# A second filler matmul and another PSUM layout in a streamed attention loop

## The chip, the cores and the metric

The kernel runs on the 8 cores of one Trainium2 chip, each core working on its own batch element with no exchange between cores. The metric is the device time of the slowest core in microseconds (us).

## What is computed

The reference takes x of 8 batch elements, 4096 positions and 1024 channels through a 16-head attention with a residual and a layer norm, then through two layers of windowed attention with a gated feed-forward block, and a last layer norm. Only the first part bears on the change:

```python
def _L0_attn_ref(x, Wq, bq, Wk, bk, Wv, bv, Wo, bo):
    H = 16; B, L, D = x.shape                     # 8, 4096, 1024
    scale = 1.0 / jnp.sqrt(D)
    Q = (x @ Wq + bq) * scale
    K = (x @ Wk + bk) * scale
    V = x @ Wv + bv
    Qr = jnp.transpose(Q.reshape(B * H, 64, L), (0, 2, 1))
    Kr = K.reshape(B * H, 64, L)
    w = softmax(jnp.matmul(Qr, Kr))               # 4096 x 4096 for each head
    a = jnp.matmul(w, transpose(V.reshape(B * H, 64, L), (0, 2, 1))).reshape(B, L, D)
    return a @ Wo + bo
x = _layernorm(x + _L0_attn_ref(x, ...))
```

The reference's reshape makes a head out of 256 positions, all channels of them, so one head's 4096 rows come from 256 columns of the transposed input.

## The kernel before

One program runs three stages one after the other: the first attention (here "the first stage"), and two layers of windowed attention and feed-forward. A helper records every operation with the resources that it reads and writes, and turns them into semaphore waits: each engine has one counter, and an operation waits until the other engines' counters have reached the last operation that it depends on. A wait that an earlier operation of the same engine has already had is dropped. TensorE does not wait for itself; it works in program order. PSUM resources are whole banks of 512 columns (`psb`), eight of them in a tensor `PS` of 4096 columns.

The first stage goes over eight pairs of heads. For each pair a front part makes Q, K and V (`s1_qkv_groups`, `s1_vt_groups`) and, interleaved, the output product of the pair before (`s1_wo_groups`); then comes the layer norm of the pair before (`s1_ln`), whose eight output DMAs stand on ScalarE's queue; then the attention (`s1_attention`).

The attention of a pair has eight blocks (`qb`) of 512 query rows, and each block has 32 iterations (`kc`) of 128 key rows:

- `emit_S` (line 510) issues a filler matmul tagged "S1 warm" (L514): 512 columns of WQ against 128 columns of WQ, written into the S buffer and overwritten at once. Its result is not read. Then two S matmuls (L524), one for each head, on 64 rows of the array each, which run side by side. Then one exponential on ScalarE over both heads, 128x1024 (L529), into one of two tiles P2.
- `emit_PV` (line 532) issues eight matmuls (L544), four for each head, that multiply a P tile with V and a column of ones and add into 260 columns of one bank for each head.
- `emit_tail` (line 548) ends a block: for each head a reciprocal on VectorE (L555), four scalings (L560), four transposes on TensorE (L568) into the same bank, and a copy to SBUF (L572).

The S buffers are two banks each. Before the change there are three, `c0 = 1024 * (1 + kc % 3)`, banks 2 to 7; the two sums stand in banks 0 and 1. TensorE's order is written out by hand: S(kc) is issued ahead of PV(kc-1), and the tail of a block is put into the next one, behind S(1) and ahead of PV(0):

```python
for kc in range(32):
    emit_S(kc, qb)
    if kc == 1 and state["pend"] is not None:
        emit_tail(state["pend"])
        state["pend"] = None
    if kc > 0:
        emit_PV(kc - 1)
emit_PV(31)
```

Per core this makes 8 x 8 x 32 = 2048 iterations and 64 tails. The layer norm of this stage uses PSUM columns 2048 to 3071 (banks 4 and 5), read last by the copies of L392 and L398.

Of the kernel before, what the change touches and what calls it, by code (L numbers as in the profile page):

```python
# [22 lines left out]
class Prog:  # L23
# [9 lines left out]
    def op(self, eng, emit, r=(), w=(), dma=False, tag=""):  # L33
        deps = list(self._take_fence(eng))
        for res in r:
            p = self.last_w.get(res)
            if p is not None:
                deps.append(p)
        for res in w:
            p = self.last_w.get(res)  # L40
            if p is not None:
                deps.append(p)
            deps.extend(self.readers.get(res, ()))
        if dma:
            self.dseq[eng] += 1
            point = ("d", eng, self.dseq[eng])
        else:
            self.cseq[eng] += 1
            point = ("c", eng, self.cseq[eng])
        for res in w:  # L50
            self.last_w[res] = point
            self.readers[res] = []
        for res in r:
            self.readers.setdefault(res, []).append(point)
        best = {}
        for (k, e, s) in deps:
            if best.get((k, e), -1) < s:
                best[(k, e)] = s
        deps = [(k, e, s) for (k, e), s in best.items()]
        self.items.append((eng, emit, deps, point, dma, tag))  # L60
        return point
# [86 lines left out]
def psb(c0, c1):  # L148
    return [f"psbank{i}" for i in range(c0 // 512, (c1 + 511) // 512)]


def build_nc(debug=False):
    nc = bass.Bass("TRN2", target_bir_lowering=False)
    P = Prog(nc)
    op = P.op
# [27 lines left out]
    PS = nc.alloc_psum_tensor("PS", [128, 4096], F32)  # L183
# [32 lines left out]
    def nxt(name, shape, dt, at=None):  # L216
        offi = cur[0] if at is None else at
        t = nc.alloc_sbuf_tensor_at(name, list(shape), dt, offset=offi)
        if at is None:
            nb = shape[1] * (2 if dt == BF16 else 4)  # L220
            cur[0] = offi + (nb + 31) // 32 * 32
        return t

    WQ = nxt("WQ", (128, 8 * D), BF16)
# [277 lines left out]
    def s1_attention(cp):  # L502
        qv = QV[cp % 2]
        kv = KV[cp % 2]
        vvt = VVT[cp % 2]
        rQ = f"QV{cp % 2}"
        rK = f"KV{cp % 2}"
        rVV = f"VVT{cp % 2}"

        def emit_S(kc, qb):  # L510
            c0 = 1024 * (1 + kc % 3)
            rS = psb(c0, c0 + 1024)
            op("tensor",
               lambda h, o2=PS[:, c0:c0 + 512]: h.matmul(  # L514
                   o2, WQ[:, 0:128], WQ[:, 0:512], start=True, stop=True),
               r=["WQ"], w=psb(c0, c0 + 512), tag="S1 warm")
            for g in range(2):
                gb = 64 * g
                lhs = kv[gb:gb + 64, kc * 128:kc * 128 + 128]
                rhs = qv[gb:gb + 64, qb * 512:qb * 512 + 512]  # L520
                o_ = PS[:, c0 + g * 512:c0 + g * 512 + 512]
                op("tensor",
                   lambda h, o2=o_, l_=lhs, r_=rhs, gb=gb:
                   h.matmul(o2, l_, r_, start=True, stop=True,  # L524
                            tile_position=(gb, 0)),
                   r=[rK, rQ], w=psb(c0 + g * 512, c0 + g * 512 + 512),
                   tag="S1 S")
            op("scalar",
               lambda h, d=P2[kc % 2], s=PS[:, c0:c0 + 1024]: h.activation(  # L529
                   d[:], s, AF.Exp, scale=1.0 / 1024.0),  # L530
               r=rS, w=[f"P2{kc % 2}"], tag="S1 exp")

        def emit_PV(kc):
            p2 = P2[kc % 2]
            rP = f"P2{kc % 2}"
            for g in range(2):
                ab = 512 * g
                for qs in range(4):
                    lhs = p2[:, g * 512 + qs * 128:g * 512 + qs * 128 + 128]
                    rhs = vvt[:, g * 2080 + kc * 65:g * 2080 + kc * 65 + 65]  # L540
                    op("tensor",
                       lambda h, l_=lhs, r_=rhs, ab=ab, qs=qs,
                              st=(kc == 0 and qs == 0), sp=(kc == 31 and qs == 3):
                       h.matmul(PS[:, ab + qs * 65:ab + qs * 65 + 65], l_, r_,  # L544
                                start=st, stop=sp),
                       r=[rP, rVV], w=psb(ab, ab + 260), tag="S1 PV")

        def emit_tail(qb):
            for g in range(2):
                ab = 512 * g  # L550
                gb = 64 * g
                rA = psb(ab, ab + 260)
                rc = PS[:, ab:ab + 260].rearrange(
                    "p (q e) -> p q e", e=65)[:, :, 64:65]
                op("vector", lambda h, rc=rc, g=g: h.reciprocal(  # L555
                    NMX[:, 8 + 4 * g:12 + 4 * g].rearrange(
                        "p (q e) -> p q e", e=1), rc),
                   r=rA, w=[f"NMXt{g}"], tag="S1 arcp")
                for qs in range(4):
                    op("vector", lambda h, qs=qs, ab=ab, g=g: h.tensor_scalar(  # L560
                        ATOK[:, qs * 64:qs * 64 + 64],
                        PS[:, ab + qs * 65:ab + qs * 65 + 64],
                        NMX[:, 8 + 4 * g + qs:9 + 4 * g + qs], None, ALU.mult),
                       r=rA + [f"NMXt{g}"], w=["ATOK"], tag="S1 anrm")
                for qs in range(4):
                    pt = PSH[0:64, 2 * ab + qs * 128:2 * ab + qs * 128 + 128]
                    op("tensor", lambda h, o2=pt, qs=qs:
                       h.transpose(o2, ATOK[:, qs * 64:qs * 64 + 64], IDBF[:]),  # L568
                       r=["ATOK", "IDBF"], w=rA, tag="S1 atr")
                src = PSH[0:64, 2 * ab:2 * ab + 512]  # L570
                op("vector",
                   lambda h, s2=src, gb=gb, qb=qb: h.tensor_copy(  # L572
                       ANB[cp % 2][gb:gb + 64, qb * 512:qb * 512 + 512], s2),
                   r=rA, w=[f"ANB{cp % 2}"], tag="S1 aev")

        state = {"pend": None}
        blocks = []
        for qb in range(8):
            def blk(qb=qb):
# [8 lines that stand above are left out]
                state["pend"] = qb  # L588
            blocks.append(blk)
        blocks.append(lambda: emit_tail(state["pend"]))  # L590
        return blocks

# [681 lines left out]
    for c in range(8):  # L1274
# [5 lines left out]
            w=["XF1"], tag="FL load1")  # L1280
        dma("sync", XF2[:].rearrange("p (m t) -> p m t", t=512), s2,
            w=["XF2"], tag="FL load2")
        op("vector", lambda h: h.tensor_tensor(XF1[:], XF1[:], XF2[:], ALU.add),
           r=["XF1", "XF2"], w=["XF1"], tag="FL add")
# [101 lines left out]
```

## Time and profile before

| | |
|---|---|
| median of 2 runs | 11377.36 us (11355.67 and 11399.05) |
| the profiled execution | 11405.63 us |
| span of its slowest core (core 2) | 11404.1 us |
| spans of the other cores | 11341.1 to 11373.9 us |
| TensorE busy on core 2 | 6855.3 us, 60% |
| ScalarE busy | 3235.1 us, 28% |
| VectorE busy | 3137.2 us, 28% |

The table says how long the engines worked, not which of them set the end; for that the chain of waits and the order of the instructions in time are read. Busy time of TensorE counts pipelined matmuls whose ends are modelled. About a fifth of the records of the filler's matmuls are missing from the trace (1632 of 2048), their weight loads are all there. PEclk in a row is the mean granted clock of TensorE as a share of 2.4 GHz, so 0.5 is 1.2 GHz.

### The profile page before, as it was taken

How to read it: one execution, taken by the hardware profiler on the slowest of the kernel's cores; microseconds unless marked ns; L12 is line 12 of the kernel's file. 1: busy time of each engine (PE TensorE's matmuls, PEld its weight loads, DVE VectorE, ACT ScalarE, POOL GpSimd, SP SyncE). 2: the span in 40 equal slices, each digit the busy share in tenths (PEclk: the TensorE clock that was granted, in tenths of full speed). 3: DMA queues.
4: the chain of work that ended last, by engine and by line, in shares of the span. 5: the costliest groups of instructions: out<-in, count | busy, mean ns of one | idle time of the engine just before them, and what ended most of it. 6: DMA issues, size and time to landing. Idle time of an engine off the chain costs nothing.

```text
span 11404.1 us, 154880 instructions; the slowest of 8 cores (11341.1 to 11404.1 us)
## 1 busy us (share of the span) xinstructions
PE 6855.3 (60%) x54762; PEld 3965.7 (35%) x55296; DVE 3137.2 (28%) x7206; ACT 3235.1 (28%) x4193; POOL 924.4 (8%) x1822
## 2 busy tenths in 40 slices
PE   5766767667676444444426888844444442888852
PEld 2333333333333112222215666622222222666630
DVE  1212022120220233333312333323333331333334
ACT  3564744647446211111111111111112110111100
POOL 0000000000000021121100000012111110000000
PEclk9988989889888755555558878865555556888865
DMA  2000000000000200000131000010100003000013
GB/s 46 16 9 23 1 23 16 9 23 1 23 9 9 60 23 23 23 23 23 37 70 25 23 24 28 21 50 23 40 28 23 23 28 73 24 23 31 23 70 114
DMA packets 195804, 337.51 MB, mean 30 GB/s; under 512 B 15504, under 2 KB 81040, under 8 KB 191972
## 3 DMA queue, kind: packets, MB, share of 16 engines
q1 hardware_dynamic: 105416, 176.47, 5.0%
q0 software_dynamic: 15904, 50.40, 2.6%
q10 hardware_dynamic: 73728, 100.70, 2.4%
q8 instruction: 458, 7.50, 0.3%
q14 instruction: 298, 2.44, 0.1%
HBM read 277.24 MB, written 100.66 MB: 33 GB/s over the span
## 4 chain that ended last, share of the span: by engine, by line
PE 45%; DVE 19%; ACT 12%; DMA 10%; issue 9%; POOL 2%; another core or an unknown queue 1%; DVEq 1%; ACTq 0%; POOLq 0%; SPq 0%
ACT P L529 9%; PE PS L1206 6%; PE PS L1211 5%; PE PS L1243 5%; PE PS L544 5%; PE PS L780 4%; PE PS L524 4%; DVE NMX L947 3%; PE PS L937 2%; PE PS L441 2%; DVE PTB L984 2%; ACT PB L956 2%; PE PS L514 2%; PE PS L995 2%; DMA W2S<-w 1%
## 5 line engine op out<-in xcount | busy, mean ns | idle before, releaser
L529 ACT ACTIVATE P<-PS 128x1024 bf16<-128x1024 f32 x2048 | 2047.4, 1023 | 882.8 <-PE PS L544 443.1
L1206 PE MATMUL PS<-H2B,W1S 128*128 128x256 bf16 x5632 | 1303.1, 281 | 52.0 <-DVE H2B L1184 27.0
L1211 PE MATMUL PS<-H2B,W1S 128*128 128x256 bf16 x5632 | 1301.6, 281 | 0.0
L544 PE MATMUL PS<-VVT,P 128*128 128x65 bf16 x16384 | 883.0, 198 | 638.8 <-ACT P L529 585.6
L544 PEld LDWEIGHTS PS<-VVT,P 128*128 128x128 bf16 x16384 | 669.5, 100 | 1200.9 <-issue 1198.1
L956 ACT ACTIVATE PB<-PS,NMX,INB 128x640 bf16<-128x640 f32 (+4 forms) x512 | 435.7, 851 | 1793.4 <-DVE NMX L951 1416.9
L1243 PE MATMUL PS<-ACTB,W2S 128*128 128x256 bf16 (+1 forms) x5632 | 816.3, 309 | 189.4 <-DVE X3T L1248 186.5
L524 PE MATMUL PS<-QV,KV 64*128 64x512 bf16 x4096 | 844.2, 409 | 72.5 <-issue 20.0
L937 PE MATMUL PS<-KT,QT 64*128 64x128 bf16 x2400 | 309.5, 280 | 942.1 <-ACT PB L956 940.6
L1243 PEld LDWEIGHTS PS<-ACTB,W2S 128*128 128x128 bf16 (+1 forms) x5632 | 593.6, 109 | 426.1 <-issue 283.1
L947 DVE TENSOR_REDUCE NMX<-PS 128x1 f32<-128x640 f32 (+4 forms) x512 | 399.7, 781 | 1156.1 <-PE PS L940 706.5
L555 DVE RECIPROCAL NMX<-PS 128x4 f32<-128x4 f32 x128 | 22.2, 173 | 2401.7 <-PE PS L544 2401.7
L514 PE MATMUL PS<-WQ 128*128 128x512 bf16 x1632 | 660.0, 404 | 0.0
L780 PE MATMUL PS<-WQKV,HT 128*128 128x512 bf16 x1464 | 523.5, 526 | 180.0 <-POOL HT L767 165.7
L1206 PEld LDWEIGHTS PS<-H2B,W1S 128*128 128x128 bf16 x5632 | 567.2, 101 | 153.0 <-issue 72.7
L1222 DVE SCALAR_TENSOR_TENSOR ACTB<-PS,B1A,GTMP 128x256 bf16<-128x256 f32 x704 | 340.3, 483 | 1017.6 <-PE PS L1206 566.6
L1211 PEld LDWEIGHTS PS<-H2B,W1S 128*128 128x128 bf16 x5632 | 567.4, 101 | 86.1 <-issue 4.2
L1215 ACT ACTIVATE GTMP<-PS,B1G 128x256 f32<-128x256 f32 x704 | 333.6, 474 | 916.9 <-PE PS L1206 783.7
L995 PE MATMUL PS<-VRING,PTB 128*128 128x65 bf16 x2400 | 211.9, 236 | 630.1 <-DVE PTB L984 578.8
L937 PEld LDWEIGHTS PS<-KT,QT 64*128 64x128 bf16 x2400 | 193.9, 119 | 1058.6 <-issue 1045.1
L995 PEld LDWEIGHTS PS<-VRING,PTB 128*128 128x128 bf16 x2400 | 144.0, 119 | 744.6 <-issue 744.6
L524 PEld LDWEIGHTS PS<-QV,KV 64*128 64x128 bf16 x4096 | 198.2, 93 | 536.4 <-issue 536.4
(162 smaller groups left out, 7386.3 us busy)
## 6 DMA issues: line engine op xcount, KB each, us to landing
W1S<-w POOLq DMA_DIRECT2D x2, 10920.0 KB, 71.8
XCs<-xT SPq DMA_DIRECT2D x8, 2048.0 KB
XRs<-xT SPq DMA_DIRECT2D x64, 256.0 KB
xA<-X1Ts ACTq DMA_DIRECT2D x64, 256.0 KB, 2.0
XR<-xA SPq DMA_DIRECT2D x64, 256.0 KB
xB<-X2T ACTq DMA_DIRECT2D x64, 256.0 KB, 3.0
xC<-X3T ACTq DMA_DIRECT2D x128, 128.0 KB, 1.7
XR<-xC SPq DMA_DIRECT2D x64, 256.0 KB
```

The source lines that it names most:

```text
L514: lambda h, o2=PS[:, c0:c0 + 512]: h.matmul(o2, WQ[:, 0:128], WQ[:, 0:512], start=True, stop=True),
L524: h.matmul(o2, l_, r_, start=True, stop=True, tile_position=(gb, 0)),
L529: lambda h, d=P2[kc % 2], s=PS[:, c0:c0 + 1024]: h.activation(d[:], s, AF.Exp, scale=1.0 / 1024.0),
L544: h.matmul(PS[:, ab + qs * 65:ab + qs * 65 + 65], l_, r_, start=st, stop=sp),
L780: h.matmul(o_, l_, r_, start=st, stop=sp),
L937: h.matmul(o2, l_, r_, start=True, stop=sp),
L947: op("vector", lambda h, s2=spsum, nb=nb, g=g: h.reduce_max(NMX[:, g:g + 1], s2[:, 0:nb * 128], axis=AX.X, negate=True), r=rS, w=[f"NMXr{g ...
L956: g32=g32: h.activation(d[:, 0:nb * 128], s2[:, 0:nb * 128], AF.Exp, bias=NMX[:, 2 + g:3 + g], scale=inb[:, g32:g32 + 1]),
L995: h.matmul(o2, d[:, jj * 128:jj * 128 + 128], r_, start=st, stop=sp),
L1206: h.matmul(pa[0:M, :], l_, r_, start=st, stop=sp),
L1211: h.matmul(pg[0:M, :], l_, r_, start=st, stop=sp),
L1243: h.matmul(pw, l_, r_, start=st, stop=sp),
```

## The change

Three edits in `s1_attention`. `emit_S` issues a second filler matmul, into the other half of its S buffer, with the same 128 columns of weights and the next 512 columns of WQ. The S buffers become two instead of three: columns 2048 to 3071 and 3072 to 4095. The two sums move from banks 0 and 1 to banks 1 and 3; the tail follows them. Nothing else differs.

```diff
         def emit_S(kc, qb):
-            c0 = 1024 * (1 + kc % 3)
+            c0 = 2048 + (kc % 2) * 1024
             rS = psb(c0, c0 + 1024)
             op("tensor",
                lambda h, o2=PS[:, c0:c0 + 512]: h.matmul(
                    o2, WQ[:, 0:128], WQ[:, 0:512], start=True, stop=True),
                r=["WQ"], w=psb(c0, c0 + 512), tag="S1 warm")
+            op("tensor",
+               lambda h, o2=PS[:, c0 + 512:c0 + 1024]: h.matmul(
+                   o2, WQ[:, 0:128], WQ[:, 512:1024], start=True, stop=True),
+               r=["WQ"], w=psb(c0 + 512, c0 + 1024), tag="S1 warm")
...
         def emit_PV(kc):
...
             for g in range(2):
-                ab = 512 * g
+                ab = 512 + 1024 * g
...
         def emit_tail(qb):
             for g in range(2):
-                ab = 512 * g
+                ab = 512 + 1024 * g
```

## Rows read from the trace of the kernel before

**Rows 1.** By stretch: length; busy PE, PEld, DVE, ACT, POOL; PEclk, DMA share, GB/s.
```profile
0.00:3797.00 3797.00, 2655.51 (x26512) 1257.07 (x26956) 664.38 (x1584) 2057.49 (x2063) 88.23 (x140) 0.89 0.06 16
3797.00:11404.00 7607.00, 4199.77 (x28250) 2708.63 (x28340) 2472.80 (x5623) 1177.63 (x2130) 836.18 (x1682) 0.66 0.13 37
```

**Rows 2.** Chain of waits, 0 to 3797 us, share of the chain by line.
```profile
by line: ACT P L529 26.6%; PE PS L544 13.8%; PE PS L524 10.7%; issue 9.7%; PE PS L441 5.9%; PE PS L514 5.5%; DVE ATOK L560 4.0%; PE PS L490 3.1%; PE PS L623 2.9%; DMA xA<-X1Ts 2.6%; DVE UNS L601 2.3%; PE PS L568 1.6%; DVE ANB L572 1.4%; PE 
```

**Rows 3.** Instructions of lines L529 and L514: count, duration min/median/max in ns.
```profile
L529 ACT ACTIVATE P<-PS x2048: 1017/1024/1026, 136.3 to 3789.6; 128x1024 bf16<-128x1024 f32 x187
...
L514 PE MATMUL PS<-WQ x1632: 377/379/618, 134.8 to 3788.7; 128*128 128x512 bf16 x182
```

**Rows 4.** Chain of waits in order of time: start us, us, what; one round.
```profile
2062.80 1.03 ACT P L529
2063.83 0.14 issue
2063.97 0.41 PE PS L544 x8
2064.37 0.21 PE PS L514
2064.59 0.32 PE PS L524 x2
2064.91 0.17 PE PS L544 x2
2065.09 1.03 ACT P L529
```

**Rows 5.** Timeline, one loop row, then tails: start us, us, engine, line, idle before.
```profile
2064.88 0.40 PE L544 MATMUL PS<-VVT,P 128*128 128x65 bf16 x8
...
2068.56 0.41 PE L544 MATMUL PS<-VVT,P 128*128 128x65 bf16 x8 [0.98 <-ACT P L529]
...
2069.76 0.39 PE L524 MATMUL PS<-QV,KV 64*128 64x512 bf16 x2
...
2070.85 0.38 PE L568 MATMUL PS<-IDBF,ATOK 128*64 128x128 bf16 x4 [0.70 <-DVE ATOK L560]
...
2073.56 0.61 PE L568 MATMUL PS<-IDBF,ATOK 128*64 128x128 bf16 x4 [2.33 <-DVE ATOK L560]
...
2074.10 0.40 PE L544 MATMUL PS<-VVT,P 128*128 128x65 bf16 x4
...
2116.46 0.38 PE L568 MATMUL PS<-IDBF,ATOK 128*64 128x128 bf16 x4 [2.33 <-DVE ATOK L560]
```

**Rows 6.** Timeline after a tail: two exponentials in a row.
```profile
2077.89 1.02 ACT L529 ACTIVATE P<-PS 128x1024 bf16<-128x1024 f32 x1 [0.50 <-PE PS L544]
...
2079.41 2.06 ACT L529 ACTIVATE P<-PS 128x1024 bf16<-128x1024 f32 x2 [0.49 <-PE PS L544]
```

**Rows 7.** Busy time by stretch, columns as in rows 1: seven blocks with their tails.
```profile
1126.00:1424.00 298.00, 221.83 (x2469) 106.29 (x2514) 22.09 (x79) 221.64 (x222) 0.00 (x0) 0.93 0.01 1
...
3017.00:3318.00 301.00, 223.22 (x2469) 106.92 (x2514) 23.14 (x82) 223.32 (x222) 0.00 (x0) 0.92 0.01 1
```

**Rows 8.** Timeline, 512-column matmuls back to back: at 2.4 GHz, at 1.2 GHz.
```profile
976.04 1.90 PE L623 MATMUL PS<-UNS,WOA 128*128 128x512 bf16 x8
...
497.73 3.19 PE L623 MATMUL PS<-UNS,WOA 128*128 128x512 bf16 x7 [12.74 <-DVE UNS L601]
```

**Rows 9.** Timeline at the start of an attention: the layer norm's last copy, first exponentials.
```profile
1053.84 0.69 DVE L398 COPY RSB<-PS 128x512 f32<-128x512 f32 x1 [3.01 <-PE PS L394]
...
1082.60 1.94 ACT L529 ACTIVATE P<-PS 128x1024 bf16<-128x1024 f32 x2 [31.16 <-DVE X1Ts L642]
```

**Rows 10.** Core 0: busy time of a stretch (columns as in rows 1), exponentials in it.
```profile
1666.00:1699.00 33.00, 26.60 (x279) 11.71 (x279) 2.11 (x8) 26.19 (x26) 0.00 (x0) 0.81 0.00 1
...
1684.38 2.03 ACT L529 ACTIVATE P<-PS 128x1024 bf16<-128x1024 f32 x2 [0.39 <-PE PS L544]
1686.80 2.03 ACT L529 ACTIVATE P<-PS 128x1024 bf16<-128x1024 f32 x2 [0.39 <-PE PS L544]
```

## What the change does to the time, predicted

> **What bounds the kernel now.** I read the span and the split by stage first [rows 1]. The kernel is three stages laid end to end, and the change touches only the attention of the first, which ends at 3797 us of 11404.1. The other 7607 us hold nothing that the diff names, and no core waits for another, so whatever happens must show before 3797 us.
>
> Next the chain of waits, grouped by line over that stage [rows 2]. The exponentials (L529) carry 26.6% of it, but L544, L524 and L514, all TensorE, carry another 30%, so this is no stage bound by one engine. L514 alone is on the chain for 5.5% of 3797 us, 209 us. That is the existing filler matmul, whose result nobody reads, and it delays the end.
>
> The chain in order of time shows why [rows 4]. From one exponential's start at 2062.80 to the start at 2065.09 of the one two iterations later it runs: exponential 1.03, 0.14 until its P is seen, eight PV matmuls 0.41, filler 0.21, the S pair 0.32, and 0.17 until ScalarE sees S. That is 2.29 us for two iterations. (The piece of 0.17 carries the name L544. By the program order the exponential waits for its own S pair, which comes later on TensorE than the PV it also needs, so it is S's latency.) ScalarE needs 2 x 1.024 us [rows 3], so it idles. TensorE idles too: it goes from one PV group to the next in 0.91 us when it need not wait (2063.97 [rows 4] to 2064.88 [rows 5]), 1.82 per round of 2.29. The loop through both engines is the bound, and the filler lies in it.
>
> Two other places matter. Between blocks of 32 iterations is a tail: PV(31) at 2068.56, S(1) at 2069.76, then TensorE waits for VectorE before the transposes at 2070.85 and 2073.56, and PV restarts at 2074.10 [rows 5]. Around it the granted clock falls from 2.4 to 1.2 GHz. Seven blocks with their tails show a mean of 0.93 and 0.92 [rows 7], so 14% of 298 us, about 6 us per block, is at 1.2 GHz. Some 1.2 us of that lies ahead of PV(0), the rest in iterations. There the exponentials start 1.52 us apart [rows 6] and TensorE is itself the bound.
>
> **The change, part by part.** *The second filler.* 2048 more matmuls of 512 columns, each with a weight load. Eight such matmuls in a row at 2.4 GHz took 1.90 us [rows 8]; less the 0.379 of the last one [rows 3] that is 1.52/7 = 0.217 us each, weight loads included. Bounds: nothing, if it fits into TensorE's wait; 0.379, its whole duration, if it does not overlap its neighbours. I take 0.217, because it follows a matmul of the same shape with the same weights, as in that row, and the first filler stands on the chain with 0.21 [rows 4]. It sits between PV(kc-1), which waits for the exponential, and S(kc+1), for which the next but one waits, so it lengthens each round once: 2.29 + 0.217 = 2.51. TensorE's own need grows to 2 x (0.91 + 0.217) = 2.25, still below that.
>
> At 1.2 GHz seven matmuls took 3.19 us, so (3.19 - 0.618)/6 = 0.428 each [rows 3, 8], and there every iteration pays it: 1.52 becomes 1.95.
>
> How many of each: 4.8 us per block at 1.2 GHz are 3.2 iterations, about 205 in 64 blocks. The other 1843 make 921 rounds. Warm cost: 921 x 0.217 = 200 us (0 to 349). At 1.2 GHz I assume that the clock comes back after the same time and not after the same work. Then 4.8/1.95 = 2.5 iterations are done in it, and the 0.7 left over take 1.25 each later: 0.9 per block, 56 us (0, to 205 x 0.428 = 88 if it comes back after the same work).
>
> *In the tail* S(0) and S(1) gain one filler each, 0.43 us. S(1) now starts at 2069.76 and its columns end at about 2070.15, the transposes follow at 2070.85 because VectorE is late: 0.7 us of cover, so nothing. Without that cover it would be 64 x 0.43 = 28 us. But the gap before the transposes shrinks, and in some tails the clock may hold. If it held in all, each would save 2.5 x (1.95 - 1.25) plus a quarter us on transposes and PV, 2.0 us, 128 in all. From S(1)'s end to PV(0) are 3.95 us, of which the transposes take 0.38 and 0.61, so TensorE idles 3.0; the fillers fill 0.43 of it, about a seventh, so I take a seventh: -18 us (0 to -128).
>
> *Two S buffers instead of three.* S(kc) now overwrites what exponential kc-2 read. On TensorE it stands behind PV(kc-2), which waits for that same exponential's output already, so there is no new wait, at block edges neither: S(0) and S(1) follow PV(30) and PV(31). Nothing, while PV stays ahead of S in the queue. If it did not, a whole exponential, 1.02 us, would come into the loop.
>
> *The moved accumulators* (banks 1 and 3) keep one bank per group, written and read by the same instructions: nothing. *At the start of each attention* S(0) now uses banks 4 and 5, which the layernorm's copies read last. It waits for the copy that starts at 1053.84, behind it only S(1) and PV(0) wait, and the first exponential starts at 1082.60 anyway, held behind eight output DMAs on ScalarE's queue [rows 9]. With 28 us of cover: nothing. Uncovered it would be about 1 us, seven times.
>
> Sum: 200 + 56 - 18 = +238 us. Against the profiled execution's 11405.6 that gives 11644; the median of the runs shown is 28 us lower, so 11377 + 238 = 11615 (+2.1%).
>
> **A third clock.** Core 0 spent a stretch of the same loop at a granted clock of 0.81, neither of the two levels, and its rounds took 2.42 us there (1684.38 to 1686.80) against 2.29 [rows 10]. At that clock the new matmul costs 0.217/0.81 = 0.27, so a round takes 2.69, 0.40 over today's full-clock one. The Trainium skill ("TensorE: Matmul & The Clock Gate", Part 1, the peak-current limiter) says that a whole die is held at 13/16 of the clock once three of its cores run dense matmuls, which speaks against adding matmuls on eight cores. The trace agrees on the 0.81 but no run here shows what sets it off.
>
> **The rivals.** *The 0.81 clock becomes the rule in this stage* (chance 0.20). For it: it has already held this loop on one core, and the change adds a third of TensorE's columns per iteration. Against it: core 2 ran the whole stage without it (0.89, which the drops to 1.2 GHz explain [rows 1]). Price: 921 x 0.40 + 56 - 18 = +406, so 11783 if it holds throughout, about 11700 at half.
>
> *The clock holds through the tails* (0.15). For it: the gap shrinks, and the second transposes come 1.2 GHz in one tail and still at 2.4 in the next (0.61 against 0.38 us [rows 5]), so the drop is near its edge. Against it: the 2.3 us wait behind the first transposes is untouched. Price: all 32 iterations warm, 1024 x 0.217 = 222, less what 1.2 GHz costs today, 205 x (1.52 - 1.145) = 77 and a quarter us per tail, 16: +129, so 11506 (+1.1%).
>
> *The filler fits into TensorE's wait* (0.07): the rival on the other side. TensorE idles 0.47 per round and the two fillers need 0.43. If they ran in that wait the round would stay at 2.29, which leaves +56 - 18 = +38, and with the clock held everywhere -93, 11284 (-0.8%). Against it: TensorE runs in order, and the wait is spent at a PV in front of the filler. It decides by one number: whether exponentials two apart stay at 2.29.
>
> **How the numbers follow.** The forecast (0.55) spans 11575 to 11660: the 56 and the -18 at either end and 28 us between the two bases. 0.03 is left for a filler that costs its full 0.379. For 8 in 10 I cut the far ends of the rivals: 11530 to 11780. The line of 2%, about what a measurement of this kernel can tell from no change, is 11605, inside the forecast. A little over half of it lies above, 0.32, and with the 0.81 clock and the rest slower gets 0.55. Within 2%: 0.23 from the forecast, 0.15 and most of the 0.07, 0.43. Faster by over 2% would need -228 us, more than all that 1.2 GHz costs today: 0.02.
>
> **What would show it.** In the profile of the changed kernel: exponentials two apart at 2.51 us, not 2.29; the filler's share of the chain about twice 5.5%; 1.95 us per iteration at 1.2 GHz; the wait for VectorE ahead of the first transposes still there, shrunk to about 0.3; the first exponential of an attention still released by the output copies; the first stage ending near 4035 us and the 7607 after it unchanged. A mean clock of the seven-block stretches near 0.97 or more would mean the second rival, one near 0.8 the first. If the rest of the kernel moves, or if S waits for an exponential, my reading of the dependencies is wrong.

## The result and the profile after

| | before | after |
|---|---|---|
| median of all runs | 11431.53 us (10 runs) | 11728.94 us (11 runs) |
| ratio | | 1.0195, 95% interval 1.013 to 1.026 |
| the profiled execution | 11405.63 us | 11601.58 us |
| span of its slowest core | 11404.1 us (core 2) | 11600.0 us (core 6) |

The medians take in executions in which the cores of a die ran at a lower granted clock; the ratio leaves those out, and the medians lie further apart than it. The change makes the kernel 2.0% slower; 2.1% was forecast. On the forecast's own base of 11377 us the ratio gives 11599 us, where 11615 was forecast.

Nearly all of the difference lies between the first and the last tail of the first stage. VectorE's reciprocal stands once for each head in every tail, so its first and last start measure that stretch. The rows are of the line's instructions on core 6, with count, duration in ns and first and last start; first of the kernel before, then of the one after.

```profile
L555 DVE RECIPROCAL NMX<-PS x128: 164/174/183, 175.7 to 3794.9; 128x4 f32<-128x4 f32 x128
```

```profile
L559 DVE RECIPROCAL NMX<-PS x128: 164/174/184, 184.5 to 4017.4; 128x4 f32<-128x4 f32 x128
```

3619.2 us have become 3832.9: +213.7. Ahead of the first reciprocal core 6 took 8.8 us longer, behind the last one 6.9 (7575.7 and 7582.6 us): what the diff does not touch hardly moved. Of the 64 tails 56 follow another tail of the same pair of heads; their mean distance, "a block" in what follows, went from 42.95 us (core 2, the slowest before) to 46.35 (core 6, the slowest after). The cores of one execution lie within 0.2 us of each other in it, 42.88 to 43.08 and 46.17 to 46.35.

The chain of waits of the changed kernel in order of time shows the round, as [rows 4] did before (start us, us, what):

```profile
2198.34 1.03 ACT P L533
2199.37 0.14 issue
2199.50 0.40 PE PS L548 x8
2199.91 0.22 PE PS L514
2200.12 0.21 PE PS L518
2200.34 0.32 PE PS L528 x2
2200.66 0.18 PE PS L548 x3
2200.84 1.03 ACT P L533
```

Every piece is as long as before, and L518, the second filler, stands among them with 0.21. From exponential to exponential are 2.50 us, 2.29 before. Grouped by line over the stage, the chain of waits has the two fillers side by side:

```profile
by line: ACT P L533 24.1%; PE PS L548 15.4%; PE PS L528 9.1%; issue 7.0%; PE PS L514 6.4%; PE PS L518 6.3%; PE PS L441 5.6%; DVE ATOK L564 3.7%; PE PS L490 3.0%; PE PS L627 2.9%; DMA xA<-X1Ts 2.4%; DVE UNS L605 2.2%; PE PS L572 1.4%; DVE AN
```

12.7% of the chain for work whose result nobody reads, 5.5% in [rows 2].

A tail and what follows it, TensorE's rows of the timeline (start us, us, engine, line, idle before); they answer to [rows 5, 6]:

```profile
2187.59 0.39 PE L528 MATMUL PS<-QV,KV 64*128 64x512 bf16 x2
2188.25 0.38 PE L572 MATMUL PS<-IDBF,ATOK 128*64 128x128 bf16 x4 [0.28 <-DVE ATOK L564]
2190.96 0.38 PE L572 MATMUL PS<-IDBF,ATOK 128*64 128x128 bf16 x4 [2.33 <-DVE ATOK L564]
...
2192.20 0.62 PE L514 MATMUL PS<-WQ 128*128 128x512 bf16 x1
...
2194.15 0.62 PE L514 MATMUL PS<-WQ 128*128 128x512 bf16 x1
```

The wait ahead of the first transposes shrank from 0.70 to 0.28 us and still ends with VectorE; the second one is 2.33 as before. At 1.2 GHz an iteration takes 1.95 us, 1.52 before. And the clock, by stretches of nearly seven blocks (columns as in rows 1):

```profile
1150.00:1465.00 315.00, 267.25 (x2691) 108.67 (x2690) 21.59 (x77) 224.62 (x221) 0.00 (x0) 0.95 0.01 1
1655.00:1970.00 315.00, 264.67 (x2665) 107.53 (x2663) 23.66 (x84) 222.08 (x218) 0.00 (x0) 0.96 0.00 1
```

A mean of 0.955 is 9% at 1.2 GHz, 28 us in 315, or about 4.2 us per block of 46.35, where it was about 6 [rows 7]. Over all 56 blocks of each core the clock records give means of 4.0 to 4.6 us, against 5.7 to 6.2 before.

The start of an attention, to compare with [rows 9]:

```profile
1113.66 0.69 DVE L398 COPY RSB<-PS 128x512 f32<-128x512 f32 x1 [3.01 <-PE PS L394]
...
1142.40 1.94 ACT L533 ACTIVATE P<-PS 128x1024 bf16<-128x1024 f32 x2 [31.14 <-DVE X1Ts L646]
```

The first exponential is still released by the output copies, 28.7 us behind the layernorm's last one.

### The profile page after: what moved, and what is told of

The parts are those of the page before. It is cut to its first block, busy times and chain, and to the rows that moved or that the text cites. A ratio compares the mean times of both kernels' runs of the same rounds, so it can differ in the third digit from the quotient of the medians.

```text
span 11600.0 us, 159509 instructions; the slowest of 8 cores (11521.2 to 11600.0 us)
## 1 busy us (share of the span) xinstructions
PE 7291.6 (63%) x57344; PEld 3981.5 (34%) x57344; DVE 3138.7 (27%) x7206; ACT 3276.5 (28%) x4193; POOL 925.5 (8%) x1822
## 4 chain that ended last, share of the span: by engine, by line
PE 47%; DVE 18%; ACT 12%; DMA 10%; issue 8%; POOL 2%; another core or an unknown queue 1%; DVEq 1%; ACTq 0%; POOLq 0%; SPq 0%
ACT P L533 8%; PE PS L548 5%; PE PS L1210 5%; PE PS L1215 5%; PE PS L1247 5%; PE PS L784 5%; DVE NMX L951 3%; PE PS L528 3%; PE PS L514 2%; PE PS L941 2%; PE PS L518 2%; PE PS L441 2%; DVE PTB L988 2%; ACT PB L960 2%; PE PS L999 2%
## 5 line engine op out<-in xcount | busy, mean ns | idle before, releaser
L533 ACT ACTIVATE P<-PS 128x1024 bf16<-128x1024 f32 x2048 | 2088.8, 1024 | 1060.1 <-PE PS L548 641.0
L1210 PE MATMUL PS<-H2B,W1S 128*128 128x256 bf16 x5632 | 1243.1, 273 | 54.5 <-DVE H2B L1188 27.0
L1215 PE MATMUL PS<-H2B,W1S 128*128 128x256 bf16 x5632 | 1241.1, 273 | 0.0
L514 PE MATMUL PS<-WQ 128*128 128x512 bf16 x2048 | 814.8, 398 | 0.0
L518 PE MATMUL PS<-WQ 128*128 128x512 bf16 x2048 | 812.0, 396 | 3.4 <-DVE RSB L398 2.8
L784 PE MATMUL PS<-WQKV,HT 128*128 128x512 bf16 x1536 | 550.4, 536 | 166.2 <-POOL HT L771 166.2
L1210 PEld LDWEIGHTS PS<-H2B,W1S 128*128 128x128 bf16 x5632 | 552.1, 98 | 140.1 <-issue 75.5
L1215 PEld LDWEIGHTS PS<-H2B,W1S 128*128 128x128 bf16 x5632 | 552.3, 98 | 73.9 <-issue 5.8
```

Of the source, the lines that this page charges most:

```text
L514: lambda h, o2=PS[:, c0:c0 + 512]: h.matmul(o2, WQ[:, 0:128], WQ[:, 0:512], start=True, stop=True),
L518: lambda h, o2=PS[:, c0 + 512:c0 + 1024]: h.matmul(o2, WQ[:, 0:128], WQ[:, 512:1024], start=True, stop=True),
L784: h.matmul(o_, l_, r_, start=st, stop=sp),
L1210: h.matmul(pa[0:M, :], l_, r_, start=st, stop=sp),
L1215: h.matmul(pg[0:M, :], l_, r_, start=st, stop=sp),
```

## The experiments

The theory is that of the prediction: the filler costs because it stands ahead of S in the loop through both engines, once per two iterations, and the rest of the change costs nothing. Its rivals are that the new layout matters, that the amount of TensorE work costs wherever it stands, and that the clock explains the difference. Each kernel is compared by the stretch from the first to the last reciprocal (3619 us before, on core 6 and on core 2) and by its block.

### The layout alone

```diff
-            c0 = 1024 * (1 + kc % 3)
+            c0 = 2048 + (kc % 2) * 1024
...
-                ab = 512 * g
+                ab = 512 + 1024 * g
```

> Only the new PSUM layout (two S buffers, sums in banks 1 and 3), one filler as before. Theory (the second filler in the loop is the whole cost): no new wait, so exponentials two apart stay at 2.29 us, a block of 32 iterations with its tail at 42.95 us, the first stage ends where it ended, ratio 1.000 within 0.005. Rival (two buffers bind, or the layout brings something by itself): the round moves off 2.29 by more than 0.02 us and the block by more than 0.4 us, up or down.

Ratio 0.993, interval 0.962 to 1.023: too wide to decide. The profile decides. Reciprocals on core 6, and two exponentials from the timeline of core 4:

```profile
L555 DVE RECIPROCAL NMX<-PS x128: 161/173/183, 176.4 to 3789.6; 128x4 f32<-128x4 f32 x128
```

```profile
2130.37 2.05 ACT L529 ACTIVATE P<-PS 128x1024 bf16<-128x1024 f32 x2 [0.24 <-PE PS L524]
2132.66 2.06 ACT L529 ACTIVATE P<-PS 128x1024 bf16<-128x1024 f32 x2 [0.24 <-PE PS L524]
```

3613.2 us, a round of 2.29 and a block of 42.92 us: the kernel before to within 0.2%. Two S buffers serve as well as three, and the moved sums cost nothing.

### The second filler alone

```diff
                r=["WQ"], w=psb(c0, c0 + 512), tag="S1 warm")
+            op("tensor",
+               lambda h, o2=PS[:, c0 + 512:c0 + 1024]: h.matmul(
+                   o2, WQ[:, 0:128], WQ[:, 512:1024], start=True, stop=True),
+               r=["WQ"], w=psb(c0 + 512, c0 + 1024), tag="S1 warm")
```

> Only the second filler, with the old layout of three S buffers and sums in banks 0 and 1. Theory: everything that the change costs is here: exponentials two apart at 2.51 us, block 46.3 us, ratio about 1.02. Rival (the layout costs or gains): the block differs from the 46.35 us of the changed kernel by more than 0.4 us.

Its five times, 11599 to 11933 us, give no ratio; the profiled execution took 11602.4 us, that of the changed kernel 11601.6. Reciprocals on core 6, exponentials on core 4:

```profile
L559 DVE RECIPROCAL NMX<-PS x128: 161/173/184, 181.7 to 4008.0; 128x4 f32<-128x4 f32 x128
```

```profile
2155.62 2.12 ACT L533 ACTIVATE P<-PS 128x1024 bf16<-128x1024 f32 x2 [0.38 <-PE PS L548]
2158.13 2.12 ACT L533 ACTIVATE P<-PS 128x1024 bf16<-128x1024 f32 x2 [0.38 <-PE PS L548]
```

3826.3 us, a round of 2.51, a block of 46.22 us on core 6 and 46.33 on core 4. The filler by itself is the change.

### Both fillers, issued behind S

The layout is the changed kernel's; beside it:

```diff
-            op("tensor",
-               lambda h, o2=PS[:, c0:c0 + 512]: h.matmul(
-                   o2, WQ[:, 0:128], WQ[:, 0:512], start=True, stop=True),
-               r=["WQ"], w=psb(c0, c0 + 512), tag="S1 warm")
             for g in range(2):
...
                    r=[rK, rQ], w=psb(c0 + g * 512, c0 + g * 512 + 512),
                    tag="S1 S")
+            op("tensor",
+               lambda h: h.matmul(PS[:, 0:512], WQ[:, 0:128],
+                                  WQ[:, 0:512], start=True, stop=True),
+               r=["WQ"], w=psb(0, 512), tag="S1 fill")
+            op("tensor",
+               lambda h: h.matmul(PS[:, 1024:1536], WQ[:, 0:128],
+                                  WQ[:, 0:512], start=True, stop=True),
+               r=["WQ"], w=psb(1024, 1536), tag="S1 fill")
             op("scalar",
```

> The changed kernel's layout and its two fillers, but both issued behind the S pair instead of ahead of it, into banks 0 and 2 that nobody reads. Same TensorE work, other place. Theory (the place in the loop costs): the loop through S loses both fillers, 2.29 - 0.21 = 2.08 us, and TensorE's own need of 2 x 1.13 = 2.25 us becomes the bound, so exponentials two apart at 2.25; at 1.2 GHz still 1.95 us per iteration; block about 43 us, ratio 0.995 to 1.005. Rival (the amount of TensorE work costs, wherever it stands, by load or by clock): 2.51 us, block 46 us, ratio 1.02.

Its five times, 11382 to 11923 us, give no ratio; the profile decides. Reciprocals on core 6, and TensorE's rows of one iteration on core 2:

```profile
L559 DVE RECIPROCAL NMX<-PS x128: 161/173/184, 174.8 to 3724.9; 128x4 f32<-128x4 f32 x128
```

```profile
2104.08 0.41 PE L548 MATMUL PS<-VVT,P 128*128 128x65 bf16 x8
2104.42 0.39 PE L520 MATMUL PS<-QV,KV 64*128 64x512 bf16 x2
2104.74 0.39 PE L525 MATMUL PS<-WQ 128*128 128x512 bf16 x1
2104.97 0.38 PE L529 MATMUL PS<-WQ 128*128 128x512 bf16 x1
2105.18 0.41 PE L548 MATMUL PS<-VVT,P 128*128 128x65 bf16 x8
```

As many matmuls of the same shapes as in the changed kernel, and 3550.1 us instead of 3832.9. TensorE now works without a gap, 1.10 us per iteration, 2.20 per round (2.25 expected), and that is the bound: its PV matmuls waited for an exponential 72 times in the stage on core 2, against 962 times in the changed kernel on core 6. The block is 41.87 us. Not the amount of work made the changed kernel slower, but the place in the queue.

### No filler at all

```diff
-            op("tensor",
-               lambda h, o2=PS[:, c0:c0 + 512]: h.matmul(
-                   o2, WQ[:, 0:128], WQ[:, 0:512], start=True, stop=True),
-               r=["WQ"], w=psb(c0, c0 + 512), tag="S1 warm")
```

> The kernel before without any filler matmul. Theory on the path: at 2.4 GHz the round falls to 2.08 us plus what ScalarE needs to start, about 2.10. Open is the clock. If it still comes back after each tail, 14 rounds per block save 0.19 each: block 40.2 us, about -170 us, ratio 0.985. If without the filler TensorE stays at 1.2 GHz after the tail, a round takes 1.03 + 0.14 + 0.62 + 0.54 + 0.2 = 2.5 us for all 32 iterations: block 46 us, about +190 us, ratio 1.017. I hold the second likelier, because in the row of the changed kernel the clock came back sooner with more work.

Ratio 1.012, interval 1.002 to 1.022. Two exponentials on core 4, and a stretch of its loop (columns as in rows 1):

```profile
2107.57 2.13 ACT L525 ACTIVATE P<-PS 128x1024 bf16<-128x1024 f32 x2 [0.36 <-PE PS L540]
2110.06 2.14 ACT L525 ACTIVATE P<-PS 128x1024 bf16<-128x1024 f32 x2 [0.35 <-PE PS L540]
```

```profile
2106.00:2380.00 274.00, 227.76 (x2007) 115.56 (x2006) 20.27 (x72) 198.99 (x197) 0.00 (x0) 0.50 0.00 1
```

The second branch: the granted clock is 0.50 all through, 1.2 GHz, and a round takes 2.49 us. The block was 44.99 us, 1 us below the 46 expected. So the first filler earns its place: it costs 0.21 us per round, and with it the clock comes back after each tail, which it did in no block here.

### One filler, issued behind S

The kernel of the two fillers behind S, less the one into bank 2:

```diff
-            op("tensor",
-               lambda h: h.matmul(PS[:, 1024:1536], WQ[:, 0:128],
-                                  WQ[:, 0:512], start=True, stop=True),
-               r=["WQ"], w=psb(1024, 1536), tag="S1 fill")
```

> One filler for each S, as in the kernel before, but issued behind the S pair into bank 0, with the changed kernel's layout. Theory (the place in the loop costs): the round loses 0.21 and is 2.08 us, TensorE's own need is only 2 x (1.10 - 0.22) = 1.77; at 1.2 GHz 1.52 us per iteration as before, and the clock comes back as before, since TensorE is as busy there. 14.2 rounds per block save 0.21 each: block 40.0 us, about -190 us, ratio 0.984. Rival (ScalarE's start-up or the shared array hold the round near 2.2, as with two fillers behind S): block 41.9 us, ratio 0.994.

Ratio 0.984, interval 0.976 to 0.992. Reciprocals on core 6, and one row of exponentials on core 4:

```profile
L555 DVE RECIPROCAL NMX<-PS x128: 164/174/183, 174.3 to 3593.5; 128x4 f32<-128x4 f32 x128
```

```profile
2099.37 26.88 ACT L529 ACTIVATE P<-PS 128x1024 bf16<-128x1024 f32 x26 [0.21 <-PE PS L520]
```

26 exponentials in 26.88 us are 1.034 each, 2.07 a round; the block is 39.84 us. The very filler of the kernel before, moved behind S, gives back the 0.21 us that it took.

### Fillers in the tails only

```diff
                        NMX[:, 8 + 4 * g + qs:9 + 4 * g + qs], None, ALU.mult),
                        r=rA + [f"NMXt{g}"], w=["ATOK"], tag="S1 anrm")
+                for _ in range(2 if g == 0 else 9):
+                    op("tensor",
+                       lambda h: h.matmul(PS[:, 3072:3584], WQ[:, 0:128],
+                                          WQ[:, 0:512], start=True, stop=True),
+                       r=["WQ"], w=psb(3072, 3584), tag="S1 fill")
                 for qs in range(4):
                     pt = PSH[0:64, 2 * ab + qs * 128:2 * ab + qs * 128 + 128]
```

> The kernel before, with the loop untouched, and fillers only in the tails: two ahead of the first transposes and nine ahead of the second, in bank 6, where TensorE waits 0.70 and 2.33 us for VectorE. It prices the clock alone. Theory: the granted clock stays at 2.4 GHz through the tails, iterations of 1.52 us become 1.145, the tail keeps its 5.4 us: 77 + 16 us over 64 tails, block 41.5 us, about -90 us, ratio 0.992. Rival (the clock drops for another reason than the idle tail): cold stretches stay, block 42.9 us; or the fillers delay the transposes: block over 43.

Ratio 0.9915, interval 0.987 to 0.996. Reciprocals on core 6; on core 4 TensorE's rows in a tail, and two stretches of two blocks:

```profile
L555 DVE RECIPROCAL NMX<-PS x128: 164/174/184, 170.0 to 3705.6; 128x4 f32<-128x4 f32 x128
```

```profile
2105.53 0.61 PE L567 MATMUL PS<-WQ 128*128 128x512 bf16 x2
2106.31 0.38 PE L573 MATMUL PS<-IDBF,ATOK 128*64 128x128 bf16 x4 [0.17 <-DVE ATOK L560]
2106.85 1.89 PE L567 MATMUL PS<-WQ 128*128 128x512 bf16 x8 [0.16 <-issue]
2109.02 0.38 PE L573 MATMUL PS<-IDBF,ATOK 128*64 128x128 bf16 x4 [0.28 <-DVE ATOK L560]
```

```profile
2104.00:2187.00 83.00, 65.17 (x734) 31.10 (x749) 6.76 (x24) 63.66 (x64) 0.00 (x0) 1.00 0.01 1
2187.00:2270.00 83.00, 65.38 (x738) 31.07 (x747) 6.76 (x24) 63.10 (x64) 0.00 (x0) 1.00 0.01 1
```

The transposes still wait for VectorE, 2.71 us apart as before, the gaps are nearly filled, and the clock is 1.00. 3535.6 us, a block of 41.43. This prices the drop to 1.2 GHz: 42.95 - 41.43 = 1.52 us per block, 97 us in all.

### The change with filled tails

The changed kernel, with the same loop in the tail, into bank 0:

```diff
+                for _ in range(1 if g == 0 else 9):
+                    op("tensor",
+                       lambda h: h.matmul(PS[:, 0:512], WQ[:, 0:128],
+                                          WQ[:, 0:512], start=True, stop=True),
+                       r=["WQ"], w=psb(0, 512), tag="S1 fill")
```

> The changed kernel with fillers in the tails, one ahead of the first transposes and nine ahead of the second, so that the clock is held as in the kernel before with the same tails (block 41.43 us). What is left between the two is the second filler at 2.4 GHz alone. Theory: 16 rounds per block cost 0.217 each, block 41.43 + 3.47 = 44.9 us; against the changed kernel's 46.35 that leaves 1.45 us per block for the clock, as much as the same tail fillers took from the kernel before (1.52). Rival (the second filler has a cost besides its columns): block over 45.4 us.

Its three times, 11635 to 11759 us, give no ratio; the profile decides. Reciprocals on core 2:

```profile
L559 DVE RECIPROCAL NMX<-PS x128: 164/173/183, 179.9 to 3936.9; 128x4 f32<-128x4 f32 x128
```

The block is 44.86 us. With the clock held in both, the second filler costs 44.86 - 41.43 = 3.43 us per block, 0.214 for each of 16 rounds. And 46.35 - 44.86 = 1.49 is what the clock costs the changed kernel, no more than the 1.52 before.

On cores 6 and 7 of the same execution the granted clock was 0.81 in the loop from 1699 to 3295 us. Two exponentials on core 6 there, two iterations apart:

```profile
2151.35 1.02 ACT L533 ACTIVATE P<-PS 128x1024 bf16<-128x1024 f32 x1 [0.38 <-PE PS L548]
...
2154.03 1.02 ACT L533 ACTIVATE P<-PS 128x1024 bf16<-128x1024 f32 x1 [0.39 <-PE PS L548]
```

A round of 2.68 us, where the prediction had 2.69 for the third clock; the blocks there took some 48 us.

### A third filler

The changed kernel with one more filler ahead of S:

```diff
                r=["WQ"], w=psb(c0 + 512, c0 + 1024), tag="S1 warm")
+            op("tensor",
+               lambda h, o2=PS[:, c0:c0 + 512]: h.matmul(
+                   o2, WQ[:, 0:128], WQ[:, 0:512], start=True, stop=True),
+               r=["WQ"], w=psb(c0, c0 + 512), tag="S1 warm 3")
```

> The changed kernel with a third filler ahead of S. Theory: each filler ahead of S lengthens the round by 0.217: 2.51 becomes 2.72 us (TensorE's own need is then 2 x 1.34 = 2.69, just below), at 1.2 GHz 2.38 us per iteration; block 46.35 + 14.2 x 0.217 + 0.6 = 50.0 us. Rival (the second filler cost because of a threshold, and a third costs much more or nothing): block off 50.0 by more than 1 us.

Reciprocals and two exponentials, both on core 4:

```profile
L563 DVE RECIPROCAL NMX<-PS x128: 164/174/183, 186.3 to 4240.9; 128x4 f32<-128x4 f32 x128
```

```profile
2109.20 1.02 ACT L537 ACTIVATE P<-PS 128x1024 bf16<-128x1024 f32 x1 [0.34 <-PE PS L552]
...
2111.93 1.02 ACT L537 ACTIVATE P<-PS 128x1024 bf16<-128x1024 f32 x1 [0.35 <-PE PS L552]
```

A round of 2.73, a block of 49.81 us (49.81 to 50.08 on cores 2 to 5, which kept to the two levels in the stage; the one time taken was 11957.8 us). The third costs what the second did: no threshold.

### The filler behind S and the filled tails

The kernel with one filler behind S, and in its tails:

```diff
+                for _ in range(2 if g == 0 else 9):
+                    op("tensor",
+                       lambda h: h.matmul(PS[:, 0:512], WQ[:, 0:128],
+                                          WQ[:, 0:512], start=True, stop=True),
+                       r=["WQ"], w=psb(0, 512), tag="S1 fill")
```

> Both: one filler behind S, and the fillers in the tails (bank 0). Theory: the two gains add, since one shortens the rounds at 2.4 GHz and the other makes all rounds such: 32 iterations at 1.04 and a tail of 5.4 us, block 38.6 us, about -280 us, ratio 0.975. Rival (with the loop shorter, the clock drops in it or TensorE's load brings the clock of 0.81): block over 40 us.

Ratio 0.977, interval 0.972 to 0.983: faster than both kernels. Reciprocals on core 6, exponentials on core 4:

```profile
L555 DVE RECIPROCAL NMX<-PS x128: 164/174/183, 174.1 to 3511.2; 128x4 f32<-128x4 f32 x128
```

```profile
2099.66 19.73 ACT L529 ACTIVATE P<-PS 128x1024 bf16<-128x1024 f32 x19
```

3337.1 us, 282 less than before, where the two gains alone were 200 and 84: they add. The block is 38.19 us.

### Filled tails, no filler in the loop

The kernel with fillers in the tails only, less the filler of the loop:

```diff
-            op("tensor",
-               lambda h, o2=PS[:, c0:c0 + 512]: h.matmul(
-                   o2, WQ[:, 0:128], WQ[:, 0:512], start=True, stop=True),
-               r=["WQ"], w=psb(c0, c0 + 512), tag="S1 warm")
```

> No filler in the loop, only the fillers in the tails (two and nine). It asks what the loop's filler buys. Theory (it brings the clock back after idle time; where TensorE starts cold, a loop without it stays cold): each attention starts after some 28 us of idle TensorE at 1.2 GHz and stays there, 2.49 us per round as in the loop without any filler, and the tail's eleven fillers cost 0.43 each at that clock, more than the wait that they fill: block 45 to 47 us. Rival (the tail's fillers alone bring the clock back): 2.07 us per round, block 38.2 us, faster than every kernel so far.

Neither came. First reciprocals of tails in a row on core 1, then on core 5 of the same execution:

```profile
1201.92 0.18 DVE L551 RECIPROCAL NMX<-PS 128x4 f32<-128x4 f32 x1 [32.51 <-PE PS L540]
1239.94 0.18 DVE L551 RECIPROCAL NMX<-PS 128x4 f32<-128x4 f32 x1 [32.51 <-PE PS L540]
```

```profile
1176.24 0.18 DVE L551 RECIPROCAL NMX<-PS 128x4 f32<-128x4 f32 x1 [37.99 <-PE PS L540]
1220.52 0.18 DVE L551 RECIPROCAL NMX<-PS 128x4 f32<-128x4 f32 x1 [37.99 <-PE PS L540]
```

Blocks of 38.0 us stand beside blocks of 44.3, and cores differ in the same pair of heads. The clock explains both kinds. First three stretches of the block of core 5 that begins at 1176.24 us, then the whole block of core 1 (columns as in rows 1):

```profile
1176.24:1180.24 4.00, 4.00 (x16) 1.24 (x15) 2.38 (x9) 1.94 (x2) 0.00 (x0) 0.50 0.00 0
1180.24:1187.24 7.00, 5.25 (x61) 2.71 (x58) 0.99 (x4) 3.65 (x4) 0.00 (x0) 0.99 0.01 2
1187.24:1220.50 33.26, 29.84 (x268) 15.11 (x266) 0.00 (x0) 26.89 (x27) 0.00 (x0) 0.50 0.00 1
```

```profile
1201.92:1239.94 38.02, 26.51 (x342) 14.34 (x343) 3.38 (x13) 31.47 (x32) 0.00 (x0) 1.00 0.01 1
```

On core 5 the clock was back some 4 us after the tail's first reciprocal, and fell again 7 us later with the loop running; on core 1 it stayed up. By the clock records of all eight cores it was back within 12 us in all of the 448 blocks. In 220 it then stayed up (blocks under 40.5 us), in 224 it fell again soon and stayed at 1.2 GHz (blocks over 43 us), and 4 lie between. A block at 2.4 GHz can be followed by either kind. So the tail's fillers, by which this kernel differs from the one without any, bring the clock back, but by themselves do not keep it up through the block; with a filler in the loop besides, the kernel with filled tails kept it in all 56 blocks of six cores and in 55 of the other two. What decides a given block stays open. And 38.02 us, the block of core 1 without a filler in the loop, is also the shortest block of the kernel with one filler behind S and filled tails: there that filler costs nothing.

The one time taken was 11504 us, longer than before, but not for the first stage: on its slowest core, core 2, the stretch between the reciprocals was 3587.8 us against 3619.3. The rest, which the diff does not touch, took 7732 us there (from 3770 on) at a mean clock of 0.64, against 7607 at 0.66 [rows 1].

## Why the prediction was right, point by point

*The loop through both engines as the bound, the filler in it.* Right: the round is 2.50 to 2.51 us as worked out, with every other piece of the chain within 0.01 us of before, and the filler moved behind S costs nothing in it.

*0.217 us per filler.* Right: 0.214 at a held clock, and again 0.22 for a third. Back-to-back matmuls of the same shape elsewhere in the kernel were the right row to price it from.

*1.95 us per iteration at 1.2 GHz.* Right, but what was built on it was not. The prediction let the clock come back after the same time as before, and added 56 us; it let the clock hold in one tail of seven, and took 18 off. The clock fell in 443 of the 448 blocks that the eight cores show, yet came back sooner: about 4.2 us per block at 1.2 GHz instead of 6. So the 56 had a wrong premise, since the time at 1.2 GHz was not fixed, and the 18 one that came true in 5 of 448. The held-clock pair shows what is left: 1.49 us per block against 1.52, so the drop costs the changed kernel what it cost the old one, to within the 0.2 us by which cores differ. Put in the terms of that pair, the predicted 238 is 222 for 16 rounds at 2.4 GHz in each of 64 blocks and 16 for the clock; measured were 3.43 x 64 = 219 and about -2. That the sum came within 25 us of the 214 to 218 measured owes something to luck: two wrong terms of opposite sign nearly cancelled.

*The tail's cover of 0.7 us, the two S buffers, the moved sums, the start of an attention: nothing.* Right. The cover shrank to 0.28 us, 0.43 less, and the layout alone is the kernel before.

*The rivals.* That the filler fits into TensorE's wait is false for a filler ahead of S; behind S one fits whole (1.034 us per iteration), and two leave 1.10, still under the 1.145 of the kernel before. That the clock holds through the tails: it did not; that took ten or eleven more matmuls in each tail, with a filler in the loop besides. That 0.81 becomes the rule: no core of the profiled execution has it, and core 6 has a mean of 0.91 over the first stage. Its price was right where it came, a round of 2.68 us against 2.69. The median of all eleven runs, 11729 us, lies where the prediction put this rival (about 11700 at half), and beyond the forecast's own 11660; the kernel before spreads too, from 11342 to 11627 us. How often 0.81 comes with either kernel was not tested by an experiment. The prediction's argument against it, that core 2 ran the stage without it, is weaker than it looks: in that trace cores 0 and 1 have it at 1457 to 1827 and 1957 to 2162 us, and cores 2 and 3 at 6471 to 6841 and 6971 to 7176, two like stretches some 5014 us later by their own time. What links them no run here shows.

## What to carry to other kernels

Filler matmuls are priced by their place first: ahead of the matmul that another engine waits for, each lengthened this loop by its 0.21 us; behind it, in TensorE's own wait, one was free, and two left TensorE no wait. Read the round from the chain of waits, then look for the wait in it and put the filler there. A filler pays where it prevents the clock's drop: fill the long gap itself, and keep one in the loop, behind the matmul that is waited for, so that the clock stays up.

## What the runs showed of the hardware

- The same loop without a filler ran at either level. Without fillers in the tails it stayed at a granted clock of 0.50, with TensorE's matmuls recorded as busy for 227.76 of 274 us. With them it was seen at 0.50 (29.84 of 33.26 us) and at 1.00 (26.51 of 38.02 us), and it fell from 0.99 to 0.50 while the loop ran.
- The time at 1.2 GHz after a tail, which I had taken as fixed, was shorter with more fillers in the loop: 5.7 to 6.2 us per block with one (the kernel before, the layout alone, one behind S), 4.0 to 4.6 with two, ahead of S or behind it, and 3.8 to 4.6 with three.
- At a granted clock of 0.81 a round of this loop took 2.68 us with two fillers ahead of S, against 2.51 at 1.00.
- From the S pair, on half the rows of the array each, to a full-array matmul TensorE took some 0.1 us longer than from one full-array matmul to the next: with the fillers behind S 0.32 us pass from the S pair's start to the first filler's, 0.23 and 0.21 from each filler to the next start, all after 512 columns. What takes the 0.1 us no run separates.
